# Eight stacked transfers in four steps of two

### What is the reference?

```
x = layernorm(x + gated_attention(x))
h = rmsnorm(x, g1);  q = h @ Wq;  c = h @ Wdkv;  k = c @ Wuk;  v = c @ Wuv
a = softmax(where(causal, q k^T / sqrt(8), -1e9));  x1 = x + (a @ v) @ Wo
t = rmsnorm(x1, g2);  combine = softmax of the 2 largest of (t @ gate_w)
out = sum_e combine[:, e] * (silu(t @ w1[e]) @ w2[e])
x = layernorm(x + x1 + out)
```

### What does the change do?

The eight transfers of a batch's "stack" are issued in four steps of two: keys in steps 0 and 1, queries in steps 2 and 3, two bands in each. The steps lie 1.5 slots apart. The waits stand in the first step alone. The sync engine's other steps ("shift", "ship", "store") keep their places and are sorted among them. Nothing else is changed, and the transfers are the same.

```
 OF_BATCH:
-    ("stack", 0): -24.707,
+    ("stack", 0): -24.707, ("stack", 1): -23.207, ("stack", 2): -21.707, ("stack", 3): -20.207,
 OF_SECOND:
-    ("stack", 0): -17.1,
+    ("stack", 0): -17.100, ("stack", 1): -15.600, ("stack", 2): -14.100, ("stack", 3): -12.600,
...
                 elif what == "stack":
-                    sp.wait_ge(s["stored"], 16 * STORE_MOVES * b)
-                    wait(sp, "st_ps", WEIGHT_STEPS * NG * (b - 1))
-                    for tile, dram in ((kT, stackk), (qT, stackq)):
-                        rows = dram.rearrange("(g a m) j t -> a (m j) g t", g=NG, a=4)
-                        for a in range(4):
-                            sp.dma_start(tile[R * a:R * a + SHIFT, b % 2, :, :].bitcast(F32), rows[a]
-                                         ).then_inc(s["stacked"], 16)
+                    if n == 0:
+                        sp.wait_ge(s["stored"], 16 * STORE_MOVES * b)
+                        wait(sp, "st_ps", WEIGHT_STEPS * NG * (b - 1))
+                    tile, dram = (kT, stackk) if n < 2 else (qT, stackq)
+                    rows = dram.rearrange("(g a m) j t -> a (m j) g t", g=NG, a=4)
+                    for a in range(2 * (n % 2), 2 * (n % 2) + 2):
+                        sp.dma_start(tile[R * a:R * a + SHIFT, b % 2, :, :].bitcast(F32), rows[a]
+                                     ).then_inc(s["stacked"], 16)
```

More of the change, by code:

```diff
@@ L682 @@
     ("next", 0): -33.955, ("nextT", 0): -30.295, ("raw", 0): -29.083, ("raw", 1): -27.189, ("raw", 2): -26.367,
-    ("store", 0): -24.827, ("stack", 0): -24.707, ("turn", 0): 8.91, ("turn", 1): 15.27, ("turn", 2): 23.809,
+    ("store", 0): -24.827, ("stack", 0): -24.707, ("stack", 1): -23.207, ("stack", 2): -21.707, ("stack", 3): -20.207, ("turn", 0): 8.91, ("turn", 1): 15.27, ("turn", 2): 23.809,
     ("turn", 3): 26.893, ("attnT", 0): 29.556, ("project", 0): 30.938, ("statistics", 0): 30.508,
@@ L699 @@
     ("next", 0): -24.238, ("nextT", 0): -22.588, ("raw", 0): -21.58, ("raw", 1): -19.469, ("raw", 2): -18.26,
-    ("store", 0): -17.37, ("stack", 0): -17.1,
+    ("store", 0): -17.37, ("stack", 0): -17.100, ("stack", 1): -15.600, ("stack", 2): -14.100, ("stack", 3): -12.600,
 }
```

### What does the profiler show before the change?

One profiled execution on the slowest core, in us unless ns is written; L12 is line 12 of the kernel. 1 busy time (PEld: TensorE's weight loads), 2 busy tenths in 40 slices (PEclk: granted clock), 3 DMA queues, 4 the chain that ended last, 5 costly groups with the idle time before them and its releaser, 6 DMA issues.

```text
span 623.4 us, 13514 instructions
## 1 busy us (share of the span) xinstructions
PE 590.6 (95%) x4708; PEld 390.1 (63%) x4723; DVE 486.7 (78%) x1797; ACT 404.6 (65%) x690; POOL 316.4 (51%) x382
## 2 busy tenths in 40 slices
PE   7999999899899999999999999999999999999995
PEld 4586544354356666666666666656666766667885
DVE  2857879868688889887998898869887987863465
ACT  3564557365557686777668757766777677776563
POOL 8141512413424468545646565456545655557763
PEclk9999989679879999999999999989999999999998
DMA  9701005206100600070017001600061000000000
GB/s 305 251 3 35 1 3 166 41 3 177 30 1 20 186 3 2 11 200 16 2 42 183 2 2 60 164 3 2 16 189 21 4 1 19 3 3 17 2 18 18
DMA packets 25269, 34.67 MB, mean 56 GB/s; under 512 B 7849, under 2 KB 14450, under 8 KB 24946
## 3 DMA queue, kind: packets, MB, share of 16 engines
q1 hardware_dynamic: 24450, 33.80, 19.1%
q10 hardware_dynamic: 752, 0.01, 0.1%
HBM read 20.17 MB, written 13.11 MB: 53 GB/s over the span
## 4 chain that ended last, share of the span: by engine, by line
PE 59%; DVE 15%; DMA 5%; SPq 5%; issue 3%; ACT 1%; POOL 1%; DVEq 0%; POOLq 0%; ACTq 0%
PE turn L1221 14%; PE turn L1212 12%; PE psV L1277 10%; PE psW L1265 6%; PE psS L1247 6%; DVE psS L1498 5%; DMA qT<-shiftT 4%; SPq L961 4%; PE turn L1157 2%; DMA stackq<-qs 2%; PE turn L1178 2%; PE turn L1191 1%; DVE top L1498 1%; SPq L979 1%; DVE lgx L1539 1%
## 5 line engine op out<-in xcount | busy, mean ns | idle before, releaser
L1498 DVE CUSTOM_DVE_ANT_0 psS<-psS,maskb 128x128 f32<-128x128 f32 (+1 forms) x498 | 232.6, 519 | 50.8 <-PE psS L1247 48.4
L1405 ACT ACTIVATE prob<-psW 128x1024 f32<-128x1024 f32 (+1 forms) x192 | 183.4, 955 | 80.3 <-PE psW L1265 79.2
L1049 POOL TENSOR_SCALAR_AFFINE_SELECT prob<-prob 128x512 f32<-128x512 f32 x128 | 80.9, 644 | 183.2 <-ACT prob L1405 183.1
L1221 PE MATMUL turn<-wexp,late 128*128 128x128 f32 x1016 | 127.7, 279 | 0.9
L1221 PEld LDWEIGHTS turn<-wexp,late 128*128 128x128 f32 x1016 | 119.6, 192 | 10.6 <-issue 5.6
L1247 PE MATMUL psS<-kT,qT 24*128 24x256 f32 (+1 forms) x498 | 109.5, 415 | 7.0 <-DVE top L1498 5.5
L1563 DVE SCALAR_TENSOR_TENSOR late<-late,turn 128x512 f32<-128x512 f32 x128 | 86.5, 682 | 24.3 <-ACT late L1363 22.3
L1265 PE MATMUL psW<-qT,kT 26*128 26x256 f32 (+2 forms) x512 | 95.5, 409 | 9.7 <-DMA qT<-shiftT 6.7
L1277 PE MATMUL psV<-prob,va 128*32 128x512 f32 (+3 forms) x1024 | 94.6, 467 | 0.4 <-issue 0.4
L1363 ACT ACTIVATE late<-turn 128x512 f32<-128x512 f32 x128 | 77.0, 603 | 25.7 <-PE turn L1212 22.3
L1061 POOL TENSOR_TENSOR late<-late,comb 128x512 f32<-128x512 f32 x62 | 65.0, 1048 | 40.5 <-ACT late L1370 37.6
(11 more groups left out here) (283 smaller groups left out, 762.6 us busy)
## 6 DMA issues: line engine op xcount, KB each, us to landing
kT<-stackk SPq DMA_DIRECT2D x28, 192.0 KB
qT<-stackq SPq DMA_DIRECT2D x28, 192.0 KB
qT<-shiftT SPq DMA_DIRECT2D x256, 2.0 KB
stackk<-ks SPq DMA_DIRECT2D x7, 512.0 KB, 2.8
stackq<-qs SPq DMA_DIRECT2D x7, 512.0 KB, 4.2
prob<-in_xT SPq DMA_DIRECT2D x4, 512.0 KB, 6.7
X<-in_x SPq DMA_DIRECT2D x1, 2048.0 KB, 15.7
out<-late SPq DMA_DIRECT2D x8, 256.0 KB, 5.7
```

Source lines behind the costliest of these rows:

```text
L1049: pool.affine_select(out=blk, in_=blk, compare_op=ALU.is_ge, fill=0.0, base=0, pattern=[[0, 4], [1, P]], channel_multiplier=-1).then_inc(s ...
L1221: last = mm(into[:, D * c:D * c + D], hid[:, n % 2, k, P * c:P * c + P], wexp2[:, n, k, :], start=(k == 0), stop=(k == 1))
L1405: A(into, src, ACT.Exp).then_inc(s["exp_ready"], 1)
L1498: last = V.tensor_tensor_reduce(at, at, maskb[:, T - P * (c + 1):T], 1.0, BIG, ALU.add, ALU.max, top[:, u % 2, c, 2 * p + j:2 * p + j + 1])
```

### How long did it take before?

| what | value |
|---|---|
| median of 3 runs | 624.49 us |
| the profiled execution: time, span | 625.2 us, 623.4 us |
| TensorE busy | 590.6 us (95%) |
| VectorE, ScalarE, GpSimd busy | 486.7 (78%), 404.6 (65%), 316.4 us (51%) |
| granted TensorE clock, mean | 0.967 of full speed |
| granted clock in tenths, 40 slices of 15.6 us | 9999989679879999999999999989999999999998 |
| kT<-stackk and qT<-stackq | 28 transfers each, 192 KB each |
| qT<-shiftT | 256 transfers, 2 KB each |
| chain: landing of qT<-shiftT | 1.58 us at 83.86; 5.31 at 110.15; 4.77 at 156.17; 6.17 at 401.44; 5.13 at 466.04 |

### Did it help?

Change in run time: -0.72%.

The changed kernel takes 618.96 us (median of 14 runs, 613.88 to 621.42), the kernel before 622.92 us (median of 14 runs beside them, 620.32 to 625.37). The ratio is 0.9928, 95% interval 0.9899 to 0.9958: faster by 0.72%, or 4.5 us of 622.92. The profiled execution of the changed kernel took 620.92 us.

What follows compares the result with a forecast made beforehand. TensorE, busy for 95% of the span, was taken to bound the stage. Row waits gone (-6.7), a new score wait (+1.5) and clock recovery (-2.5) sum to about -7.5 us, giving 617 us, range 610 to 623.

Steps and rivals of the forecast that it cites:

- The row queues behind the stack: Row of maxima lands in 5.31 us behind eight stacked transfers, 1.58 with nothing ahead; split steps land it 2 to 4 earlier.
- the sync engine's issue time counts as well in later batches: In later batches the sync engine goes straight from stack to row, so its issue time adds delay; no separate size given.
- Most of the 6.7 us of waiting goes: TensorE's five waits for the row of maxima, 6.7 us in all, mostly vanish because the row lands earlier.
- A new wait of 1 to 2 us at batch 1's first score: Batch 1's other six transfers leave after the row and land at about 120, so TensorE waits 1 to 2 us.
- The granted clock recovers by 2 to 3 us around the first two stops: The clock, 6 to 8 tenths in slices around the first two stops, recovers in part, giving 2 to 3 us.
- The sum: Whole kernel: waits gone, new wait and clock recovery add as -6.7 + 1.5 - 2.5, about -7.5 us.
- The feared way to a slower kernel: Batch 1's new wait is several us and lowers the clock, later rows still queue: about 629 us; slower by over 1% 0.06.

### Why was the prediction right in its main step and wrong about the clock?

The main cause of the 4.5 us: four stops of TensorE, in which it waited for the small row of maxima that lay in the DMA queue behind 1.5 MB of stacked queries and keys, are gone (5.98 us), and one stop of 1.03 us, for stacked queries that now leave later, has come. That is 4.95 us by these two profiles against 4.5 us measured (ratio 0.9928, 0.9899 to 0.9958, or 2.6 to 6.3 us).

That the two sizes agree so well is in part luck, as the stops differ between executions. In the profiles of kernels that left some of these batches as they were, the stop of batch 1 was 1.43 and 0.70 us, that of batch 2 0.80 and 0.92, of batch 6 0.52 and 1.05, of batch 7 0.56 and 0.27; the new stop was 0.73, 2.07 and 2.36 us in three kernels with batch 1 split. By the means over all profiles that have each of them, 4.08 us went and 1.55 us came, 2.5 us in all, just under the low end of what was measured. What the rest may be is not shown.

- **The row queues behind the stack: right, and shown.** In the kernel before, the last transfers of a row took 4.77 to 6.17 us to land behind the eight stacked transfers, and 1.58 us with nothing ahead. With all eight issued in one unbroken burst behind the row in batches 2 to 7, no stop at the row was left there and the ratio was 0.9916. In the changed kernel the row of batch 1 was issued at 106.52 us against 106.18 before and landed 3.4 us earlier; those of batches 2 and 6 landed 1.8 and 5.2 us earlier, where 2 to 4 us were forecast. That the sync engine's issue time counts as well in later batches was not borne out: batch 2's row was issued 1.35 us later than before, and its stop was gone. The Trainium skill, in "DMA: Bandwidth & Descriptors", section "Queues, rings and completion order", says that on each DMA engine descriptors are consumed in ring order; the landing times of 1.58 and 5.31 us agree with that.
- **Most of the 6.7 us of waiting goes: the mechanism was right, the size a little high.** Of the five stops, the one of 0.75 us at 85 us has no stack ahead of it and stayed at 0.75 us. What could go was 5.98 us in that profile, and all of it went.
- **A new wait of 1 to 2 us at batch 1's first score: right.** It was 1.03 us in the changed kernel, and 0.73 to 2.36 us in the profiles of three other kernels that split batch 1. With batch 1 alone split the kernel took 622.89 us, ratio 0.9992 (0.9961 to 1.0024): the stop it removes (0.70 to 1.81 us) and the one it makes nearly cancel. With batches 2 to 7 split and batch 1 left whole the ratio was 0.9878, so no loss shows from leaving batch 1 alone.
- **The granted clock recovers by 2 to 3 us around the first two stops: wrong, and this is the step that failed.** The prediction read the low clock digits there as a consequence of the stops, and as time that comes back with them. With the stops gone the digits were no better: the low clock of one place went and that of another came. These rows give stretches of 4 us, with the granted clock third from the end; first the kernel before, then the changed one:

```profile
148.00:152.00 4.00, 4.00 (x39) 1.60 (x31) 3.76 (x19) 1.94 (x3) 1.74 (x2) 1.00 0.55 132
160.00:164.00 4.00, 3.01 (x22) 1.60 (x22) 0.78 (x3) 1.69 (x6) 0.00 (x0) 0.86 0.01 4
...
148.00:152.00 4.00, 4.00 (x21) 1.12 (x21) 2.05 (x13) 1.04 (x2) 2.24 (x2) 0.50 0.61 166
160.00:164.00 4.00, 3.90 (x34) 2.17 (x31) 3.23 (x9) 2.59 (x4) 1.23 (x2) 1.00 0.75 157
```

From 160 to 164 us the clock is below 1.00 (0.86, 0.50 and 0.50) in the three profiles that have the stop at batch 2's row, and 1.00 in the four that do not, so the reading of that place may be right. But the changed kernel is at 0.50 from 148 to 156 us, where the kernel before had 1.00, and from 84 to 180 us the mean is 0.79 against 0.82. Over the runs no rise shows: median 0.9675 over 14 runs of the changed kernel, 0.9685 over 44 runs of the kernel before, not all on one chip. At a mean clock of 0.969 the changed kernel takes 618.6 us and the kernel before 623.0 or 623.8 us on the two chips where its clocks are on record, so the gain stands without any help from the clock. A smaller part of 1 to 2 us either way is not excluded: on the same chip the median clocks of the five other kernels with a part of the change lie 0.004 below to 0.0045 above that of the kernel before, and 0.01 of clock went with some 2 to 5 us. With batches 2 to 7 split alone the gain of 7.6 us by the ratio goes beyond the 4.2 us of its stops, and there the clock may have helped.

- **The sum** was -6.7 + 1.5 - 2.5, about -7.5 us, for 617 us. With the sizes measured it is -5.98 + 1.03 + 0, or -4.95 us. The range, 610 to 623, held 618.96 us. The time came nearer to 617 us than the gain to 7.5 us, because the kernel before measured 622.92 us in the runs beside it and not 624.49. The feared way to a slower kernel, a score wait of several us that pulls the clock down, did not come.

A second explanation was tried: that only the late stops pay, as the two profiles alone suggested, because a lower clock takes the early gain back. The ratios do not settle it. With batches 1 and 2 split alone the kernel took 623.0 us (ratio 0.9984), with batches 3 to 7 alone 619.94 us (0.995), and their intervals leave room for both. At the same mean clock of 0.969, by a straight line through the runs of each kernel, the gains are 2.0 and 2.7 us, near the 1.3 and 2.4 us that their stops add up to, and together they make the whole. The median clock with batches 1 and 2 split is 0.967, against 0.968 before on the same chip, so over the runs no loss of clock shows that would take the early gain back. But the low clock near 150 us stands in three of the four profiles with batch 1 split and in none of the three without, and seven profiles are too few to say whether that is chance.

What stays open is what makes the clock fall near 147 us in some executions and not in others, and whether single stops lower it. One late stop was followed by it: in the kernel before, with a stop of 1.36 us, TensorE was busy for 2.64 of the 4 us to 408 us, and the clock of the next stretch was 0.58 (the busy time of TensorE is the first figure behind the comma, the clock the third from the end).

```profile
404.00:408.00 4.00, 2.64 (x18) 1.59 (x17) 2.55 (x8) 2.49 (x4) 3.10 (x4) 1.00 0.26 59
408.00:412.00 4.00, 4.00 (x26) 2.02 (x28) 0.75 (x2) 2.40 (x10) 0.38 (x1) 0.58 0.00 0
```

With batch 1 alone split the stop there was 1.05 us and the clock stayed at full speed:

```profile
404.00:408.00 4.00, 2.95 (x20) 1.86 (x18) 2.28 (x8) 2.75 (x4) 3.43 (x4) 1.00 0.10 26
408.00:412.00 4.00, 4.00 (x49) 2.64 (x48) 3.24 (x9) 2.70 (x11) 0.85 (x2) 1.00 0.00 0
```

### What carries over to other kernels?

A small transfer that an engine waits for should not be issued behind large ones that are needed much later: look for its time to land with and without them (5.31 against 1.58 us here) and let it go first. What counts is the order in the queue; splitting a burst helps only because something can pass, and what moves behind must still land before its own reader (the first batch's score, which left almost no gain there). Count on the stop that goes, read from more than one profile (the same stop was 1.81, 1.43 and 0.70 us here), and add nothing for the clock unless runs at several clocks show that it moves.

### What did the runs show that was not expected?

The mean granted clock of one and the same kernel on one core varied between 0.96 and 0.98 from run to run, and the time followed it: 613.88 us at 0.979 and 621.33 us at 0.960 for the changed kernel, a spread of over 7 us that is larger than the 4.5 us of the change. Stretches of 4 us wholly at half speed (0.50 of full speed, so 1.2 GHz of the two levels) move between executions, as from 148 to 156 us in three of seven profiles. Comparing two profiles stage by stage therefore put the whole gain in the later batches, though at equal clock splitting batches 1 and 2 alone gained 2.0 us.
